# A transformer layer on eight cores: attention rewritten around interleaved projections and a values-with-ones product

**Profiler page.** One profiled execution on the slowest core, in us unless ns is written; L12 is line 12 of the kernel. 1 busy time (PEld: TensorE's weight loads), 2 busy tenths in 40 slices (PEclk: granted clock), 3 DMA queues, 4 the chain that ended last, 5 costly groups with the idle time before them and its releaser, 6 DMA issues. The chain is left out here.

```text
span 3539.0 us, 39369 instructions; the slowest of 8 cores (3505.0 to 3539.0 us)
## 1 busy us (share of the span) xinstructions
PE 2632.5 (74%) x14934; PEld 1371.2 (39%) x14934; DVE 648.6 (18%) x751; ACT 885.0 (25%) x1280; POOL 743.9 (21%) x717
## 2 busy tenths in 40 slices
PE   3876777677676016841849989999999999999970
PEld 2311221221121002310314456767666666666640
DVE  0334333333332016100000000000000000000017
ACT  1042344335333002300202211313132222222222
POOL 1212202220120016003000013333323333333312
PEclk9977877877787558975979999999999999999985
DMA  8699999999997984897981359214449126711128
GB/s 190 169 109 118 109 109 109 109 110 109 109 109 99 162 150 165 156 131 180 120 123 39 123 187 337 88 35 122 150 126 319 38 64 199 238 31 43 31 88 311
DMA packets 141428, 470.25 MB, mean 133 GB/s; under 512 B 46478, under 2 KB 47295, under 8 KB 104128
## 3 DMA queue, kind: packets, MB, share of 16 engines
q0 software_dynamic: 88400, 331.89, 54.5%
q1 hardware_dynamic: 52848, 135.85, 12.2%
HBM read 805.20 MB, written 224.92 MB: 291 GB/s over the span
## 5 line engine op out<-in xcount | busy, mean ns | idle before, releaser
L857 PE MATMUL p<-xT,ringA 128*128 128x256 bf16 x5888 | 651.9, 273 | 36.0 <-ACT h L907 24.9
L877 PE MATMUL p<-ringB,h 128*128 128x512 bf16 x2944 | 646.3, 379 | 0.0
L857 PEld LDWEIGHTS p<-xT,ringA 128*128 128x128 bf16 x5888 | 575.3, 98 | 113.8 <-issue 41.8
L907 ACT ACTIVATE h<-p,b1g 128x256 bf16<-128x256 f32 x736 | 344.4, 474 | 1023.1 <-PE p L857 1001.9
L395 ACT ACTIVATE et<-pS,cst 128x1024 bf16<-128x1024 f32 x320 | 373.9, 1204 | 538.1 <-PE pS L375 394.5
L877 PEld LDWEIGHTS p<-ringB,h 128*128 128x128 bf16 x2944 | 286.3, 98 | 332.0
L842 PE MATMUL p<-ringB,h 128*128 128x512 bf16 x1024 | 237.1, 395 | 193.3 <-DVE misc L1042 168.4
L789 POOL DMA_INDIRECT ringA<-wex,widx x184 | 183.7, 999 | 518.7 <-PE p L857 406.4
L789 POOL DMA_INDIRECT ringB<-wex,widx x184 | 183.3, 996 | 508.9 <-PE p L877 440.4
L842 PEld LDWEIGHTS p<-ringB,h 128*128 128x128 bf16 x1024 | 102.8, 101 | 325.8 <-issue 215.6
L819 PE MATMUL p<-xT,ringA 128*128 128x512 bf16 x1024 | 224.3, 382 | 5.9 <-ACT h L896 5.0
(11 more groups left out here) (151 smaller groups left out, 1854.6 us busy)
## 6 DMA issues: line engine op xcount, KB each, us to landing
wex<-wr POOLq DMA_DIRECT2D x32, 4096.0 KB, 322.0
hs<-misc SPq DMA_DIRECT2D x92, 256.0 KB
wsh<-wr POOLq DMA_DIRECT2D x4, 4096.0 KB, 95.1
xs<-zeros SPq DMA_DIRECT2D x23, 512.0 KB, 8.9
xT<-xs SPq DMA_DIRECT2D x23, 512.0 KB
xstage<-x SPq DMA_DIRECT2D x16, 512.0 KB, 3.5
xres<-x SPq DMA_DIRECT2D x16, 512.0 KB, 3.7
ringA<-wsh SPq DMA_DIRECT2D x8, 1024.0 KB, 88.0
```

Of the source, the lines that this page charges most:

```text
L857: mm = pe.matmul(p1[i % 3][:, 0:BT], wslot(c)[:, (oc % 4) * 1024 + k * 128:(oc % 4) * 1024 + k * 128 + 128], xbT[b % 2][:, k * BT:(k + 1) ...
L877: mm = pe.matmul(p2[v % 4][:, :], h[:, kc * BT + t * 128: kc * BT + t * 128 + 128], wslot(c)[:, k8 * 512:(k8 + 1) * 512], start=(kc == 0), ...
L907: act.activation(out=h[:, oc * BT:(oc + 1) * BT], in_=p1[i % 3][:, 0:BT], func=AF.Silu, bias=b1g[b % 2][:, oc:oc + 1]).then_inc(h_rdy, 1)
```

**Old kernel.**

| what | value |
|---|---|
| time, median of 3 runs (lowest to highest) | 3561.77 us (3558.22 to 3564.05) |
| profiled execution, its own time | 3540.53 us |
| its span (slowest core) | 3539.0 us |
| TensorE busy | 2632.5 us, 74% |
| VectorE, ScalarE, GpSimd busy | 648.6, 885.0, 743.9 us |
| transposes and V | 0 to about 159 us |
| attention | about 159 to 1110 us, 119 us a pair |
| output projection, layernorm, router | about 1121 to 1427 us |
| first and last expert matmul of the first layer | 2085.7 and 3397.2 us |

**Computes.**

```
q, k, v = x @ Wq + bq, x @ Wk + bk, x @ Wv + bv      # 16 heads of 64; rope on q and k
attn    = softmax(q k^T / 8 + causal mask);  ctx = attn v
x       = layernorm(x + ctx @ Wo + bo)
out     = silu(x @ Ws1 + bs1) @ Ws2 + bs2            # shared expert, 1024 -> 4096 -> 1024
for e in the 2 best of 8 experts (router: relu(x Wr1 + br1) Wr2 + br2, softmax, top 2):
    out += w_e * (silu(x @ We1[e] + be1[e]) @ We2[e] + be2[e])
y       = layernorm(x + out)
```

**Modification.** Attention is written anew. Pair 0 is projected in the first stage; the projections of pair j + 1 are laid between the 40 steps of pair j. Each tile of keys is kept twice, zero-padded to 128 partitions, so a head's scores are one 128-row matmul. V lies with 64 columns of ones between the two heads, so one 128-column matmul a head gives values and sums. Tiles on the diagonal are cut to the columns that are not masked, and the mask is 128 columns wide. VectorE copies the accumulators out in four pieces, inverts and multiplies. x comes as bf16 through the software queue in four DMAs, and the transposes are bf16. Casts are issued at other places: 0 in the first stage, 1 to 4 at pairs 1, 3, 5, 7 of the projections, 5 in the output projection, 6 ahead of the scatter, 7 and 8 behind it.

```diff
...
+    wqk = ctx
...
+    VT = NCH * 192
+    VW = NT * VT
+    vbuf = st_A.enter_context(nc.sbuf_tensor("vbuf", [128, VW], BF16))
...
+    kr = [[st_A.enter_context(nc.sbuf_tensor(f"kr{i}{h}", [128, S], BF16)) for h in range(2)] for i in range(2)]
...
+    def proj_pe(pe, j, m):
+        i, k = m // 9, m % 9
+        if i < 8 and k < 8:
+            n = 8 * j + i
+            if k == 0:
+                if i == 0:
+                    pe.wait_ge(wqk_ld[j], 32)
+                if n >= 2:
+                    pe.wait_ge(t1_rdy, n - 1)
+            w = wqk[:, (2 * j + i % 2) * 1024 + k * 128:(2 * j + i % 2) * 1024 + (k + 1) * 128]
+            mm = pe.matmul(pP[n % 2][:, :], w, xbf[:, k * S + (i // 2) * 512: k * S + (i // 2) * 512 + 512],
+                           start=(k == 0), stop=(k == NCH - 1))
+            if k == NCH - 1:
+                mm.then_inc(pj_mm, 1)
+        elif k == 8 and (i > 0 or j >= 2):
+            swap_pe(pe, 8 * j + i - 1)
+    def swap_pe(pe, n):
+        pe.wait_ge(pj_ev, n + 1)
+        pe.matmul(pP[n % 2][:, :], prm[:, :], qk_sb[n % 4][:, :], start=True, stop=True).then_inc(rot_mm, 1)
+    def proj_dve(dve, j, m):
+        i, k = m // 9, m % 9
+        if i < 8 and k == 7:
+            n = 8 * j + i
+            if n >= 4:
+                dve.wait_ge(rope_c, n - 3)
+            dve.wait_ge(pj_mm, n + 1)
+            bias = (bq_sb, bk_sb)[i % 2]
+            dve.tensor_scalar_add(qk_sb[n % 4][:, :], pP[n % 2][:, :], bias[:, j:j + 1]).then_inc(pj_ev, 1)
+        elif k == 8 and (i > 0 or j >= 2):
+            swap_dve(dve, 8 * j + i - 1)
+    def swap_dve(dve, n):
+        g = (n % 8) // 2
+        if n >= 2:
+            dve.wait_ge(rope_rdy, n - 1)
+        dve.wait_ge(rot_mm, n + 1)
+        dve.tensor_tensor(t1f[n % 2][:, :], pP[n % 2][:, :], ropes[:, g * 512:(g + 1) * 512],
+                          ALU.mult).then_inc(t1_rdy, 1)
+    def rope_pool(pool, n):
+        j, i = n // 8, n % 8
+        g = i // 2
+        sl = slice(g * 512, (g + 1) * 512)
+        pool.wait_ge(pj_ev, n + 1)
+        if n >= 1:
+            pool.wait_ge(rope_rdy, n)
+        pool.tensor_tensor(tc[n % 2][:, :], qk_sb[n % 4][:, :], ropec[:, sl], ALU.mult).then_inc(rope_c, 1)
+        pool.wait_ge(t1_rdy, n + 1)
+        pool.wait_ge(rope_c, n + 1)
+        if i == 0 and j >= 2:
+            pool.wait_ge(sc_mm, STEPS * (j - 1))
+        if i % 2 == 0:
+            pool.tensor_tensor(qr[j % 2][:, sl], tc[n % 2][:, :], t1f[n % 2][:, :], ALU.add).then_inc(rope_rdy, 1)
+        else:
+            pool.tensor_tensor(kr[j % 2][0][0:64, sl], tc[n % 2][0:64, :], t1f[n % 2][0:64, :],
+                               ALU.add).then_inc(kr_half, 1)
+            pool.wait_ge(kr_half, 4 * j + i // 2 + 1)
+            pool.tensor_tensor(kr[j % 2][1][64:128, sl], tc[n % 2][64:128, :], t1f[n % 2][64:128, :],
+                               ALU.add).then_inc(rope_rdy, 1)
...
-        xstage = [ph.enter_context(nc.sbuf_tensor(f"xstage{i}", [128, D], F32)) for i in range(2)]
-        wv_sb = ph.enter_context(nc.sbuf_tensor("wv_sb", [128, 8 * D], BF16))
...
+        xst = vbuf
+        wv_sb = wo_sb
         bvb = ph.enter_context(nc.sbuf_tensor("bvb", [128, D], F32))
-        pX = [ph.enter_context(nc.psum_tensor(f"pX{i}", [128, D], F32)) for i in range(2)]
-        pV = [ph.enter_context(nc.psum_tensor(f"pV{i}", [128, 512], F32)) for i in range(2)]
-        pBC = ph.enter_context(nc.psum_tensor("pBC", [128, 512], F32))
-        zeros = ph.enter_context(nc.sbuf_tensor("zeros", [128, 2 * D], BF16))
+        zeros = bvb.bitcast(BF16)
+        pX = [ph.enter_context(nc.psum_tensor(f"pX{i}", [128, D], BF16)) for i in range(3)]
...
+                for g in range(4):
+                    pool.dma_start(out=xst[:, g * 4096:(g + 1) * 4096].rearrange("p (t d) -> p t d", t=4),
+                                   in_=d["x"][g * 512:(g + 1) * 512, :].rearrange("(t p) d -> p t d", p=128)
+                                   ).then_inc(x_ld[g], 16)
...
+                wqk_load(0)
                 for k in range(NCH):
                     pool.dma_start(out=wv_sb[:, k * D:(k + 1) * D],
                                    in_=d["wv"][k * 128:(k + 1) * 128, :]).then_inc(wv_ld, 16)
-                for j in range(NCH):
-                    pool.dma_start(out=wq_sb[j][:, :],
-                                   in_=d["wqr"][j].rearrange("p k c -> p (k c)")).then_inc(wqk_ld[j], 16)
-                    pool.dma_start(out=wk_sb[j][:, :],
-                                   in_=d["wkr"][j].rearrange("p k c -> p (k c)")).then_inc(wqk_ld[j], 16)
+                pool.memset(zeros[:, :], 0.0).then_inc(zero_rdy, 1)
+                pool.memset(ones_bb[:, :], 1.0)
+                for j in range(1, NCH):
+                    wqk_load(j)
+                cast_expert(pool, 0)
+                pool.wait_ge(xT_mm, NT)
+                pool.memset(vbuf.rearrange("p (n c) -> p n c", c=192)[:, :, 64:128], 1.0)
+                pool.wait_ge(const_ld, CONST_ALL)
+                for n in range(8):
+                    rope_pool(pool, n)
...
+                for m in range(72):
+                    proj_pe(pe, 0, m)
...
-        pCt = [ph.enter_context(nc.psum_tensor(f"pCt{i}", [128, 512], F32)) for i in range(2)]
-        pSm = [ph.enter_context(nc.psum_tensor(f"pSm{i}", [128, 512], F32)) for i in range(2)]
...
+        pC = [ph.enter_context(nc.psum_tensor(f"pC{i}", [128, 512], F32)) for i in range(2)]
...
+        def where(s):
+            j, l = s // STEPS, s % STEPS
+            w = 3 if l >= 24 else 2 if l >= 12 else 1 if l >= 4 else 0
+            return j, w, l - STEP0[w]
+        def fill(a):
+            l = a % STEPS
+            return l + 8 * (1 + (l >= 4) + (l >= 12) + (l >= 24)) + 1
...
+                for j in range(1, NCH):
+                    if j % 2 == 1:
+                        cast_expert(pool, (j + 1) // 2)
+                    if j == 3:
...
-                    if j < 5:
-                        cast_expert(pool, j + 1)
...
+                    for i in range(8):
+                        rope_pool(pool, 8 * j + i)
...
+                def scores(s):
+                    j, w, kt = where(s)
+                    if kt == 0:
+                        pe.wait_ge(rope_rdy, 8 * j + 2 * (w + 1))
+                    if s >= 2:
+                        pe.wait_ge(exp_rdy, s - 1)
+                    c0 = max(0, kt * 128 - 512 * w)
+                    diag = kt >= 4 * w
+                    for h in range(2):
+                        mm = pe.matmul(pS[s % 2][:, 512 * h + c0:512 * h + 512],
+                                       kr[j % 2][h][:, kt * 128:(kt + 1) * 128],
+                                       qr[j % 2][:, 512 * w + c0:512 * w + 512],
+                                       start=True, stop=not diag)
+                    if diag:
+                        for h in range(2):
+                            mm = pe.matmul(pS[s % 2][:, 512 * h + c0:512 * h + c0 + 128], identb[:, :],
+                                           trit[:, :], start=False, stop=True)
+                    mm.then_inc(sc_mm, 1)
...
-                    pe.matmul(pCt[W % 2][0:64, :], vbuf[:, kt * D + hA * 64: kt * D + hA * 64 + 64],
-                              et[:, 0:512], start=first, stop=False, tile_position=(0, 0),
-                              skip_group_check=True)
-                    pe.matmul(pCt[W % 2][64:128, :], vbuf[:, kt * D + hB * 64: kt * D + hB * 64 + 64],
-                              et[:, 512:1024], start=first, stop=last, tile_position=(0, 64),
-                              skip_group_check=True)
-                    pe.matmul(pSm[W % 2][0:1, :], ones_b[:, :], et[:, 0:512], start=first, stop=False,
-                              skip_group_check=True)
-                    pe.matmul(pSm[W % 2][64:65, :], ones_b[:, :], et[:, 512:1024], start=first, stop=last,
-                              tile_position=(0, 64), skip_group_check=True).then_inc(av_mm, 1)
-                def norm(W):
...
+                    for h in range(2):
+                        if first and W > 0:
+                            pe.wait_ge(pc_free, 4 * (W - 1) + 2 * (h + 1))
+                        v0 = kt * VT + j * 192 + h * 64
+                        va = vbuf[:, v0:v0 + 128]
+                        mm = pe.matmul(pC[h][:, c0:512], va, et_sb[s % 4][:, 512 * h + c0:512 * h + 512],
+                                       start=first, stop=last)
+                    mm.then_inc(av_mm, 1)
+                for t in range(ALL + 2):
+                    if t < ALL:
+                        scores(t)
+                    a = t - 2
+                    if a >= 0:
+                        j = a // STEPS
+                        if j + 1 < NCH:
+                            for m in range(fill(a - 1) if a % STEPS else 0, fill(a)):
+                                proj_pe(pe, j + 1, m)
+                        av(a)
+                        if a == STEPS * (NCH - 1):
```

(123 more changed lines are left out.)

208 lines of the change are left out of this document (32 added, 176 removed).

**Estimate beforehand.** Expert weight casts, which fill the DMA engines, were taken to bound the expert start: 1,745 us, 340 us earlier, with the 1,454 us behind it unchanged and 13 us kept back, so about 3,235 us, 8 in 10 between 3,140 and 3,350.

**After the run.** Run time went down by 3.0%.

The changed kernel is faster by 3%: the ratio to the kernel before is 0.970, 95% interval 0.967 to 0.974, so about 3456 us against 3562. The forecast was 3235 us, with a range of 3140 to 3350. The profiled execution took 3467.35 us, its span is 3465.8 us.

A forecast was written before the change was run, and what follows sets the result against it.

The forecast's parts named there:

- Attention at 60 us a pair, ending near 700 us: Attention: 60 us a pair of heads instead of 119, ending near 700 us instead of 1,110, TensorE near full clock.
- Nine casts at about 154 us each must land before the experts: Expert weight casts: about 154 us each at 109 GB/s, nine before the expert blocks, so 410 us is not the saving.
- the forecast's own terms: Cast queue ahead of the scatter: start near 110 us, 154 us a cast, 27 for wo, about 85 for other traffic.
- output projection I take as equal: Output projection, behind attention: claimed to take as long as in the kernel before, as was startup.
- not at 1300: Casts ahead of the scatter: seven instead of eight, 1,078 us of casts, with the other terms giving 1,300 us.
- not at 1360: Scatter: rows and scatters take another 60 us after 1,300, so the shared FFN resumes at 1,360 us.
- Its 385 us give an expert start of 1,745: Shared FFN: 385 us from resuming at 1,360 to the first expert matmul at 1,745, casts landing at 1,706.
- kept back 13 us more: End of the casts: 13 us held back from the saving for the longer casting tail.
- The slower side: Attention: TensorE at lower clock, exponentials not hidden, 136 us a pair, time near 3,700 us; chance of slower 0.03.
- a fixed toll of 85 us on the casts: DMA engines: about 85 us for other traffic on the same engines, added to the casts ahead of the scatter.

**Why the prediction was wrong.**

The main cause of the measured outcome: attention now ends 424 us earlier (686 us instead of 1110), but the nine DRAM-to-DRAM casts of the expert weights, for which the routed experts wait and which keep the DMA engines full, end at the same time as before (about 1850 against 1835 us), and the first expert matmul comes only 74 us earlier. While they drain, the phases behind attention hardly advance: the 512 KB tile loads of the output projection take about 60 us, where the median before was 4, and a tile 37 us instead of 8. With five of the eight routed casts left out, the new kernel with its last router weights (wr2) loaded earlier took 2888 us and the old one 3221, a gap of 333 us; with all casts in, the same two kernels took 3431 and 3559, a gap of 128.

- **Attention at 60 us a pair, ending near 700 us.** Right: 62.5 us and 686 us, at a granted clock of 0.95 where it had been 0.78. TensorE is busy for about 51 us of each pair, where 47 were forecast, and the exponentials for 40, where 41 were. What the forecast left out, 76 us of waiting for the rope product on VectorE over all pairs, is small.
- **Nine casts at about 154 us each must land before the experts, so the 410 us won in attention are not the saving.** Right in kind, and it is why the forecast wasn't 3130. The pace was near it too: 102 to 111 GB/s beside the new attention instead of 107 to 116, and the sixth cast landed at about 1160 us, where the forecast's own terms (a start at 110, six casts, 27 for wo, 85 for other traffic) give 1146.
- **"... output projection I take as equal", with the casts staying queued.** This is the step that failed. The output projection with its layernorm and router went from 306 us (1121 to 1427) to 576 us (686 to 1262). Its loads met the rest of three casts instead of one cast, and the next cast was issued only at its end, so the queue was without a cast from 1160 to 1262 us. The seventh cast landed near 1440 us, not at 1300, of which 140 us those 102 are the most; the scatter was through at 1509 us, not at 1360: 149 us late. Keeping the queue filled does not cure it: with the seventh cast issued right behind the sixth the gap was gone, but the output projection crept on until 1320 us and the kernel took 3484 to 3486 us, no less than the changed kernel's 3456. That the output projection can hardly advance while casts drain is what the forecast left out.
- **"Its 385 us give an expert start of 1,745".** This term of the sum, the stretch from the scatter to the first expert matmul, was mis-sized too: it took 502 us. Some 33 of the 117 were in the reading of the kernel before, which counted from 1700 us although TensorE went on there at 1669, two microseconds behind the end of the scatter. TensorE's first line behind the scatter, in the kernel before and in the changed kernel:

```profile
1669.54 9.31 PE L842 MATMUL p<-ringB,h 128*128 128x512 bf16 x32 [108.82 <-DVE misc L1042]
```

```profile
1515.15 8.87 PE L875 MATMUL p<-ringB,h 128*128 128x512 bf16 x31 [112.58 <-DVE misc L1075]
```

  The other 84 come because two casts instead of one drain beside the shared FFN, whose rounds of store and residual load take 30 us as long as they do: TensorE was busy for 187 of the 320 us from 1520 to 1840, and its wait there rose from 168 to 245 us. 149 + 117 = 266 us, from 1745 to 2011. In time the miss is 221 us (3235 to 3456): the forecast had kept back 13 us more, and the start times are of profiled executions, the old one 21 us under its median and the new one 11 over.
- **What looked like the culprit.** TensorE waits 314 us ahead of the output projection for wr2, two loads of a few KB issued behind the last casts of attention in the same software queue. With those loads moved ahead of two casts the wait went and only about 25 us came back (3431 us; at most 47 by the intervals): the output projection started at 681 us and crept at 36 to 38 us a tile until the same moment, 1160 us, at which the sixth cast landed. A wait may be the longest in the list and cost almost nothing, if behind it stands another that ends at the same time.
- **What the gain consists of.** Most of it is the new attention, and less the new places of the casts. With the casts issued where they were, and wr2 early, the new attention took 3476 and 3486 us where the kernel before took 3555 to 3593 beside it, some 90 us less. The new places then add some 40 to 50 us (3431 us, measured on another chip, so the size is rough): seven casts instead of eight stand ahead of the scatter, more of the shared FFN is done when the last cast lands, and the experts start 155 us behind it instead of 245. With the old attention the same move costs: each cast from the sixth on one place later took 3630 us, 1.8% more than the kernel before, because the queue then stands empty for 170 us of attention.
- **The slower side.** The forecast feared that TensorE would stay at its lower clock. No stretch of the new attention shows that; the granted clock there was 0.92 to 0.97.

On the DMA engines that loads and casts share, the Trainium skill (DMA: Bandwidth & Descriptors, "Issuing engines are not separate DMA queues") says that DMAs started by different engines "will ultimately run on the same 16 DMA engines and interleave with each other". By that sentence a load issued by SyncE isn't out of the reach of casts issued by GpSimd, and the traces agree: median 3.7 us from issue to landing where most of the output projection ran between casts, 64.0 us where it ran beside them. The forecast had used the sharing as a fixed toll of 85 us on the casts, and had not asked what it does to a loop that holds only one or two small loads in flight.

Open is what each part inside attention brings (the interleaved projections, the ones beside the values, the cut diagonal tiles): none was run alone. Nor was it tried whether casts in smaller pieces, issued between the tiles of the output projection, or deeper buffers for its loads would let it run beside them: 333 us against 128 shows what the five casts cost, not that another order would win it back. Whether the loads queue for the DMA engines themselves or for something behind them wasn't tested either.

**What to carry to other kernels.**

When a long background transfer keeps the DMA engines full, ask of every stage not only how many bytes it moves but how many load-to-use round trips it makes in series: a loop with two small loads in flight runs at the latency under load, 36 us a tile here instead of about 8. Making a compute stage shorter than the transfer that it hides moves the transfer's rest onto the next stages, so size the gain by the end of that transfer, and check it by cutting the transfer down in both kernels. And before mending the longest wait in the list, look for what ends at the same moment behind it.

**What the runs showed of the hardware.**

- A 512 KB load by the hardware queue took 3.7 us in the median in the kernel before, whose output projection ran mostly between two casts, and 64.0 us in the new kernel with wr2 early, whose output projection lay beside casts; with two casts queued there it was 60.0 us. The DMA share read 0.99 to 1.01 in those stretches, at 126 to 147 GB/s moved.
- With casts draining, the DMA engines moved 107 to 116 GB/s beside the old attention and 102 to 111 GB/s beside the new one, with the DMA share at 0.98 to 1.01 in both. Why it differs wasn't tested.
- TensorE's granted clock in attention was 0.92 to 0.97 where the projections fill the steps, and 0.78 in the kernel before, where TensorE waited for the reciprocals at each of the 32 windows (147 us in all, up to 7.1 at once). From 760 to 880 us of the new kernel with wr2 early, in which it did nothing, it was 0.50, the lower of its two levels (1.2 of 2.4 GHz).
